# A two-layer spectral convolution kernel on eight cores: evictions of layer 1 on two engines, S products ahead of the sums, S's banks reused, 18 turns moved into layer 0, last store halved

## Chip, cores and metric

The kernel runs on all 8 cores of one Trainium2 chip, one sample of the batch of 8 on each core. The metric is the device time in microseconds (us) of the slowest core.

## What is computed

Two layers, each with a residual. `_gn` is a group norm over 32 groups of two channels; the layers keep 16 modes a side of a 2-D Fourier transform of a 256x256 image with 64 channels, mix channels by mode, and go back to the image.

```python
# layer 0
x = x + silu(irfft2(mix0(rfft2(_gn(x)))) + _gn(x) @ W_res + b_res)
# layer 1
x = x + irfftn(mix1(rfftn(_gn(x)))) + _gn(x) @ skip_kernel + skip_bias
```

## The kernel before

The image of a core lies in `tiles` as slots; a slot is one of eight columns of the image: 32 values of w, all 256 rows (two blocks of 128 partitions), 64 channels, 2 MB. There are seven slots for eight columns, so one column is parked in HBM (`x1_dram`) during layer 0 and loaded back in layer 1. `SLOT0`, `COLUMNS0` say which slot and column step 0 to 7 of layer 0 works on, `SLOT1` and `COLUMNS1` the same of layer 1.

The program is a row of stages: a first pass over x (statistics and forward transform), `mixing(0)`, `layer0_pass`, `mixing(1)`, `layer1_pass`. In each stage every engine has its own program written out by hand: a loop over a clock `t`, in which each piece of work has its step, with semaphores between the engines. Engines are strictly in order, so what stands ahead of an instruction on its engine delays it.

`layer0_pass`, steps t = 0 to 63, eight to a column: TensorE makes a chunk of 512 by the skip product (L995, from `xts`) and the inverse transform (L1007); ScalarE applies silu (L1068) and GpSimd adds it to the tile (L1102, 64 adds). VectorE takes the group statistics of the new tiles by bn_stats (`bn`, L225): `BN_AT` gives each column its steps. After the last, `last_stats` (L270 to L287) joins the statistics, then a chain between VectorE and TensorE (L345, L317, L350, ...) makes the norm of layer 1.

`layer1_pass` starts with 8 steps for S (t = -8 to -1) and then does 64 steps, four to a *unit* of the output (1 MB, 16 units, `UNITS`). In a step TensorE does 8 small matmuls of the inverse transform into one PSUM bank (L1212, called *sums* here). At the last step of a unit it adds the skip product of all four banks (L1224, called the *block*), which reads tiles that VectorE has turned by 32x32 blocks (`turn_tile`, L591; tile j, one of 64, is needed by the block of step j). Then each bank is scaled out of PSUM into `done` (an *eviction*): by ScalarE (L1244) or VectorE (L1273), as `by_dve` says, four steps later (`LAG`). SyncE stores a unit once its four evictions are done.

S is the operand of the sums, made in 32 *products*: on TensorE (L563, `s_product`; eight of them 8 matmuls of 64 columns ahead of t = 0, eight more such, then sixteen of 4 matmuls of 128), on ScalarE a half-precision high part (`s_high`, L571), on VectorE the rest (`s_split`, L578). Products 8 to 31 alternate between two banks (`Sp`), so product n waits until split n-2 is done. Layer 1's sums use six other banks (`BR`): sums t wait for eviction t-6. `S_AT` gives the steps of the products, one in nearly every step from 4 to 28; the split of a step's product comes one step later on VectorE. Before, in a step of layer 1 TensorE does sums, then the block, then the S product; VectorE does split, turn, eviction; ScalarE eviction, then high part. ScalarE does all evictions of units 0 to 7, and three of four after that.

SyncE's queue of layer 1 loads the parked column when unit 1 is done (L1186) and stores the units (L1193).

## Time and profile before

| | |
|---|---|
| time, median of 2 runs | 370.02 us (366.91 and 373.13) |
| the profiled execution | 367.87 us |
| its span, first to last instruction, slowest core (core 2) | 366.1 us; all cores 359.9 to 366.1 |
| TensorE busy | 281.1 us (77%) |
| VectorE busy | 239.8 us (66%) |
| ScalarE busy | 177.7 us (49%) |
| GpSimd busy | 91.6 us (25%) |
| moved by DMA | 87.56 MB, mean 239 GB/s |
| layer 1, from its first sums to the end | 287.9 to 366.1 us |

A profile gives for each engine its instructions with start and duration, and what ended the idle time before one. Consecutive instructions of ScalarE and VectorE overlap a little in the records: an instruction recorded with 0.68 us is followed by the next after about 0.6 us. Where the engines run back to back, the distance between starts is what an instruction costs. The granted clock is TensorE's: 1.00 is 2.4 GHz, 0.50 is 1.2 GHz.

### The profile page before, as it was taken

What the parts mean: (1) busy time and instruction counts of PE and PEld (TensorE: products, weight loads), DVE (VectorE), ACT (ScalarE), POOL (GpSimd) and SP (SyncE); (2) the same over time, 40 slices, a digit from 0 to 9 for tenths busy, and PEclk for the clock granted to TensorE, in tenths of its full rate; (3) what the DMA queues carried; (4) which work ended last, traced back from release to release, by engine and by line L of the source; (5) the groups of instructions that cost most, each with busy time, mean ns of one, the idle gap of its engine ahead of it and who ended that gap; (6) DMA issues with size and microseconds to landing.
All of it is one profiled execution on the core that took longest, in us unless ns stands there. A gap on an engine that the chain in (4) does not pass through costs nothing. (4 is left out here: it accounts for less than half of the span.)

```text
span 366.1 us, 7568 instructions; the slowest of 8 cores (359.9 to 366.1 us)
## 1 busy us (share of the span) xinstructions
PE 281.1 (77%) x2932; PEld 177.1 (48%) x2932; DVE 239.8 (66%) x790; ACT 177.7 (49%) x313; POOL 91.6 (25%) x94
## 2 busy tenths in 40 slices
PE   0559875864774597999999999968863787878992
PEld 0113421442341396978868877634423454444441
DVE  0088578937300581367889499786758778968991
ACT  1012411441300853877865655552656387866552
POOL 0000000004000024868769778930202000000000
PEclk9998968896988855999999999965897599989999
DMA  7999999999899951689885875490410039655777
GB/s 202 311 331 282 285 327 311 351 335 307 261 330 339 335 221 57 180 241 302 237 310 172 288 280 181 129 318 19 167 76 2 2 118 325 250 231 218 327 312 298
DMA packets 14232, 87.56 MB, mean 239 GB/s; under 512 B 1812, under 2 KB 2420, under 8 KB 6772
## 3 DMA queue, kind: packets, MB, share of 16 engines
q1 hardware_dynamic: 14196, 87.08, 70.3%
q8 instruction: 23, 0.38, 0.4%
q14 instruction: 13, 0.11, 0.1%
HBM read 68.20 MB, written 18.87 MB: 238 GB/s over the span
## 5 line engine op out<-in xcount | busy, mean ns | idle before, releaser
L1102 POOL TENSOR_TENSOR tiles<-tiles,act_out 128x512 f32<-128x512 f32 x64 | 80.4, 1271 | 30.2 <-ACT act_out L1068 29.7
L995 PE MATMUL Rp<-Wskip,xts 128*128 128x128 f32 x512 | 74.2, 291 | 4.1 <-PEq L599 2.8
L995 PEld LDWEIGHTS Rp<-Wskip,xts 128*128 128x128 f32 x512 | 70.8, 205 | 9.5 <-issue 4.5
L225 DVE BATCH_NORM_STATS2 bst<-tiles 128x6 f32<-128x64 f32 (+1 forms) x352 | 57.3, 241 | 8.3 <-POOL tiles L1102 8.2
L225 DVE BATCH_NORM_STATS2 rows<-tiles 128x6 f32<-128x256 f32 x128 | 42.2, 411 | 26.6 <-DMA tiles<-in_x 26.6
L578 DVE TENSOR_TENSOR S<-Sp,Sh 99x512 f16<-99x512 f32 (+1 forms) x56 | 37.7, 673 | 31.1 <-ACT Sh L571 31.0
L178 PE MATMUL Yp<-tiles,tab 128*64 128x512 f32 x128 | 38.1, 750 | 24.5 <-DMA Rt<-in_tab_r 13.0
L1068 ACT ACTIVATE act_out<-Rp,itau 128x512 f32<-128x512 f32 x64 | 43.6, 684 | 21.2 <-PE Rp L1007 20.2
L571 ACT ACTIVATE Sh<-Sp,tab 99x512 f16<-99x512 f32 (+1 forms) x56 | 38.2, 685 | 14.2 <-PE Sp L563 12.7
L591 DVE STREAM_TRANSPOSE tiles<-tiles 128x512 f32<-128x512 f32 x64 | 41.1, 681 | 0.0
L178 PEld LDWEIGHTS Yp<-tiles,tab 128*64 128x64 f32 x128 | 10.5, 170 | 50.4 <-issue 20.2
L563 PE MATMUL Sp<-D,rows 96*99 96x64 f16 (+3 forms) x320 | 27.1, 225 | 10.1 <-DVE S L578 5.7
L1224 PE MATMUL Rp<-tiles,Wskip 32*64 32x512 f32 x512 | 34.1, 644 | 0.8 <-DVE tiles L591 0.8
L465 ACT ACTIVATE xts<-Yp 128x512 f32<-128x512 f32 x16 | 9.6, 597 | 51.9 <-PE Yp L178 51.9
L1244 ACT ACTIVATE xts<-Rp,itau 128x512 f32<-128x512 f32 x38 | 24.4, 685 | 14.9 <-PE Rp L1224 14.9
L563 PEld LDWEIGHTS Sp<-D,rows 96*99 96x99 f16 (+1 forms) x320 | 23.0, 137 | 17.2 <-DVE S L578 10.9
L647 DVE TENSOR_TENSOR Ob_m<-Op_m,tab 128x512 f32<-128x512 f32 x16 | 11.1, 692 | 27.8 <-PE Op_m L837 27.7
L771 ACT ACTIVATE rows<-Ob_m 128x512 bf16<-128x512 f32 x16 | 10.1, 630 | 36.9 <-DVE Ob_m L647 36.5
L1212 PE MATMUL Rp<-G,S 93*128 93x64 f16 x512 | 23.6, 197 | 5.7 <-ACT xts L1244 3.1
L1212 PEld LDWEIGHTS Rp<-G,S 93*128 93x128 f16 x512 | 19.2, 101 | 15.1 <-issue 7.7
L1007 PE MATMUL Rp<-S,G 99*128 99x512 f16 x64 | 24.9, 395 | 1.5 <-DVE S L578 1.5
L672 POOL TENSOR_TENSOR rows<-Xall,rs_m 128x128 f32<-128x128 f32 x4 | 1.7, 422 | 85.8 <-DVE rs_m L692 85.8
(162 smaller groups left out, 288.8 us busy)
## 6 DMA issues: line engine op xcount, KB each, us to landing
tiles<-in_x SPq DMA_DIRECT2D x11, 2048.0 KB, 19.7
xts<-in_xt SPq DMA_DIRECT2D x32, 512.0 KB, 5.5
out<-xts SPq DMA_DIRECT2D x11, 1024.0 KB, 5.1
tiles<-in_fw SPq DMA_DIRECT2D x4, 2048.0 KB, 19.5
more_weights_ahead<-in_fw SPq DMA_DIRECT2D x3, 2048.0 KB, 34.9
S<-in_conv SPq DMA_DIRECT2D x6, 1024.0 KB, 7.9
out<-rows SPq DMA_DIRECT2D x5, 1024.0 KB, 4.9
xts<-in_fw SPq DMA_DIRECT2D x1, 2048.0 KB, 14.8
```

Of the source, the lines that this page charges most:

```text
L178: last = nc.tensor.matmul(bank[rows * t:rows * t + rows, :], Fh[:, hb, 0:rows], tile[:, hb].rearrange("p (w c) -> p w c", c=C)[:, wide * j ...
L225: return nc.vector.bn_stats(bst[:, st, g, :], tiles.rearrange("p t b (w c) -> p (t b w) c", c=C)[:, :, 2 * g:2 * g + 2])
L563: last = nc.tensor.matmul(bank[0:K3, width * u:width * u + width], Q16[:, o0 + u].rearrange("p a k -> p (a k)"), D16[:, P * half + w0:P * ...
L571: return nc.scalar.activation(Sh[0:K3, n % 2, :].rearrange("p (w o) -> p w o", o=o), bank[0:K3, :].rearrange("p (o w) -> p w o", o=o), ACT ...
L578: return nc.vector.tensor_tensor(S16[0:K3, half, w0:w0 + width, o0:o0 + o], bank[0:K3, :].rearrange("p (o w) -> p w o", o=o), Sh[0:K3, n % ...
L591: return nc.vector.transpose(block, block)
L995: last = nc.tensor.matmul(Rp[ch % BR][:, P * i:P * i + P], xts[:, u % XT, P * wp:P * wp + P], Wskip[:, :], start=i == 0, stop=False)
L1007: nc.tensor.matmul(Rp[t % BR][:, :], G16[0:K3, P * hb:P * hb + P], S16[0:K3, t // HC, w0:w0 + 8, :].rearrange("p w c -> p (w c)"), start=F ...
L1068: nc.scalar.activation(act_out[:, ch % AO, :], Rp[ch % BR][:, :], ACT.Silu, scale=itau[:, 0:1])\
L1102: nc.gpsimd.tensor_tensor(chunk(ch), chunk(ch), act_out[:, ch % AO, :], ALU.add).then_inc(x1_ready, 1)
L1212: nc.tensor.matmul(Rp[t % BR][:, C * wp:C * wp + C].rearrange("p (b h) -> p b h", b=HB), S16[0:K3, t // HC, w0:w0 + 2, :].rearrange("p w c ...
L1224: last = nc.tensor.matmul(Rp[(t - 3 + quadrant) % BR][C * odd:C * odd + C, :].rearrange("p (w b h) -> p w b h", w=8, b=HB), Wq[rows, k, :] ...
```

## The change

1. Layer 1's evictions of units 0 to 7: steps 1 and 3 of a unit go to VectorE, 0 and 2 to ScalarE, both ahead of the split (or high part) of their step; a unit's four are done in the first two steps after it. In units 8 to 14 all four are ScalarE's, one a step. The last unit's are split between both and each is done in two halves of 256 columns, and its store goes out in two halves of 512 KB.
2. In layer 1 the product of a step stands ahead of its sums, from step 1 on (`S1_AT`), in six steps of seven.
3. From step 32 on the sums use eight banks, with the two of S, so sums g wait for eviction g-8.
4. 16 turns move into layer 0 (`TURN_AT` there) and the two of `mixing(1)` are now tiles 16 and 17, so layer 1 has 46 turns left: six in steps 2 to 11, then one a step from 16 to 55 (tile t + 8). To make that possible the columns are reordered: layer 1 begins with columns 4 and 5, which layer 0 finishes in its steps 2 and 3. The parked column is now layer 1's step 3, not its last; it is loaded when unit 1 is done, as before, and its turns begin at step 16.
5. Layer 0's statistics of column step 2 take four steps of eight groups instead of eight steps of four.
6. Products 8 to 31 load 128 columns of weights instead of 93 or 99, in both layers (`taken`); the room of rows is 32 columns longer, with zeros.

```diff
-COLUMNS0 = (4, 5, 6, 7, 3, 0, 1, 2)
-SLOT0 = tuple(st % SLOTS for st in range(MSTEPS))
-COLUMNS1 = (0, 1, 2, 3, 7, 5, 6, 4)
-SLOT1 = (5, 6, 0, 4, 3, 1, 2, 5)
+COLUMNS0 = (6, 7, 4, 5, 3, 0, 1, 2)
+SLOT0 = (2, 3, 0, 1, 4, 5, 6, 2)
+COLUMNS1 = (4, 5, 7, 6, 3, 0, 1, 2)
+SLOT1 = (0, 1, 3, 0, 4, 5, 6, 2)
+RELOADED = 3
...
-TURNED_EARLY = 2
+TURNED_EARLY = 18
...
             K3 = 3 * Q16.shape[3]
+            taken = K3 if n < S_EARLY else P
...
-                BN_AT = {SCH * (st + 1) + 4 + i: (st, (0, HB), st, 4 * i, 4 * i + 4) for st in range(3) for i in range(SCH)}
+                BN_AT = {SCH * (st + 1) + 4 + i: (st, (0, HB), st, 4 * i, 4 * i + 4) for st in range(2) for i in range(SCH)}
+
+                TURN_AT = {SCH * (st + 1) + 8 + i: range(SCH * (st - 2) + 2 * i, SCH * (st - 2) + 2 * i + 2)
+                           for st in (2, 3) for i in range(SCH // 2)}
...
+                        for j in TURN_AT.get(t, ()):
+                            if j % SCH == 0:
+
+                                v.wait_ge(f_ready, misc.index(("h", j // SCH + 2)) + 1)
+                                v.wait_ge(bn_done, j // SCH + 3)
+                            turn_tile(j).then_inc(turned_tiles, 1)
...
+                all_banks = [*Sp, *Rp[2:], *Rp[:2]]
+
+                def bank_of(g):
+                    return Rp[g % BR] if g < HC else all_banks[(g - HC) % 8]
+
+                def before(g):
+
+                    return g - BR if g < HC else g - 8 if g >= HC + 2 else -1
+
+
+                S1_AT = {t: n for n, t in enumerate([*range(-S_EARLY, 0), *(1 + 7 * i // 6 for i in range(24))])}
+
+
+                TURN_AT = {t: j for t, j in zip([2, 3, 6, 7, 10, 11, *range(16, NCH)], range(TURNED_EARLY, NCH))}
 
 
                 def by_dve(g):
-                    return g // UC >= UNITS // 2 and g % UC == 1 or g == NCH - 1
...
+                    return g % 2 == 1 and (g < HC or g >= LAST)
...
+                def put_out_at(eng, t, dve):
+
+                    for g in range(t - t % UC - UC, t - t % UC):
+                        if 0 <= g < LAST and by_dve(g) == dve and t % UC == (g % UC // 2 if g < HC else g % UC):
+                            put_out(eng, g)
+                    if t == NCH:
+                        for part in range(2):
+                            for g in range(LAST, NCH):
+                                if by_dve(g) == dve:
+                                    put_out(eng, g, part)
...
                     for t in STEPS:
                         rows_by_dve(v, t, Qf, Q16, high, low, third, q_ready)
-                        if t - 1 in S_AT:
-                            n = S_AT[t - 1]
+                        put_out_at(v, t, True)
+                        if t - 1 in S1_AT:
+                            n = S1_AT[t - 1]
                             v.wait_ge(sh_ready, n + 1)
...
+                        if t in TURN_AT:
+                            if TURN_AT[t] == SCH * RELOADED:
+                                v.wait_ge(loaded, 16)
+                            turn_tile(TURN_AT[t]).then_inc(turned_tiles, 1)
```

What stands in TensorE's queue at the start of layer 1, before (`Sp_2` is a bank of S, the product; `S_2` and `G` make the sums, `Wskip` the block):

```order
L1212 MATMUL Rp_2<-G,S_2 128x64 x32
L1224 MATMUL Rp_2<-tiles,Wskip 64x512 x16
L1212 MATMUL Rp_2<-G,S_2 128x64 x8
L563 MATMUL Sp_2<-D,rows 93x64 x8
L1212 MATMUL Rp_2<-G,S_2 128x64 x8
L563 MATMUL Sp_2<-D,rows 93x64 x8
L1212 MATMUL Rp_2<-G,S_2 128x64 x8
L563 MATMUL Sp_2<-D,rows 93x64 x8
```

and now (L571 is the product, L1272 the sums, L1284 the block):

```order
L1272 MATMUL Rp_2<-G,S_2 128x64 x8
L571 MATMUL Sp_2<-D,rows 128x64 x8
L1272 MATMUL Rp_2<-G,S_2 128x64 x8
L571 MATMUL Sp_2<-D,rows 128x64 x8
L1272 MATMUL Rp_2<-G,S_2 128x64 x8
L571 MATMUL Sp_2<-D,rows 128x64 x8
L1272 MATMUL Rp_2<-G,S_2 128x64 x8
L1284 MATMUL Rp_2<-tiles,Wskip 64x512 x16
L571 MATMUL Sp_2<-D,rows 128x64 x8
```

Three products stand ahead of the first block that came behind it. After that the row is alike: product, sums, product, sums, and a block behind every fourth sums.

VectorE's queue in units 4 and 5 of layer 1, before (L578 the split, L591 the turn):

```order
L591 STREAM_TRANSPOSE tiles<-tiles 128x512 x2
L578 TENSOR_TENSOR S_2<-Sp_2,Sh 93x128x4
L591 STREAM_TRANSPOSE tiles<-tiles 128x512
L578 TENSOR_TENSOR S_2<-Sp_2,Sh 93x128x4
L591 STREAM_TRANSPOSE tiles<-tiles 128x512
```

and now, steps 16 to 19 (L1214 the eviction, L586 the split, L599 the turn):

```order
L1214 TENSOR_SCALAR xts<-Rp_2,itau 128x16x32
L586 TENSOR_TENSOR S_2<-Sp_2,Sh 93x128x4
L599 STREAM_TRANSPOSE tiles<-tiles 128x512
L1214 TENSOR_SCALAR xts<-Rp_2,itau 128x16x32
L586 TENSOR_TENSOR S_2<-Sp_2,Sh 93x128x4
L599 STREAM_TRANSPOSE tiles<-tiles 128x512
L586 TENSOR_TENSOR S_2<-Sp_2,Sh 93x128x4
L599 STREAM_TRANSPOSE tiles<-tiles 128x512
L586 TENSOR_TENSOR S_2<-Sp_2,Sh 93x128x4
L599 STREAM_TRANSPOSE tiles<-tiles 128x512
```

Two evictions have come into a unit's eight instructions, and the first of them stands ahead of a split.

VectorE's queue in layer 0 from the last splits to the joining of the statistics, now:

```order
L226 BN_STATS bst<-tiles 128x6 x24
L599 STREAM_TRANSPOSE tiles<-tiles 128x512 x8
L226 BN_STATS bst<-tiles 128x6 x32
L599 STREAM_TRANSPOSE tiles<-tiles 128x512 x4
L226 BN_STATS bst<-tiles 128x6 x8
L599 STREAM_TRANSPOSE tiles<-tiles 128x512 x2
L226 BN_STATS bst<-tiles 128x6 x8
L599 STREAM_TRANSPOSE tiles<-tiles 128x512 x2
L226 BN_STATS bst<-tiles 128x6 x16
```

Before, this place is one row of 92 bn_stats; the 16 turns are new in it.

## Rows read from the trace of the kernel before

**Rows 1.** Windows, layer 1 by unit: span, each engine's busy time (count), clock, DMA share, GB/s

```profile
287.90:293.00 5.10, 5.08 (x64) 2.60 (x64) 2.96 (x5) 0.00 (x0) 0.00 (x0) 0.54 0.01 3
...
314.50:320.20 5.70, 4.38 (x89) 2.73 (x82) 4.94 (x9) 4.70 (x8) 0.00 (x0) 1.00 0.47 193
320.20:327.40 7.20, 5.88 (x85) 3.33 (x82) 5.25 (x9) 4.70 (x8) 0.00 (x0) 0.76 0.53 217
...
349.80:353.10 3.30, 3.12 (x73) 1.64 (x65) 3.15 (x5) 1.84 (x3) 0.00 (x0) 1.00 0.80 325
```

**Rows 2.** Timeline of a unit in layer 1's first half: start, duration, engine, instruction [idle before]

```profile
303.74 0.54 PE L563 MATMUL Sp<-D,rows 96*93 96x64 f16 x8
...
304.32 0.68 ACT L571 ACTIVATE Sh<-Sp,tab 93x512 f16<-93x512 f32 x1 [1.14 <-PE Sp L563]
...
305.03 0.69 DVE L578 TENSOR_TENSOR S<-Sp,Sh 93x512 f16<-93x512 f32 x1 [0.96 <-ACT Sh L571]
...
305.64 0.70 DVE L591 STREAM_TRANSPOSE tiles<-tiles 128x512 f32<-128x512 f32 x1
...
305.77 0.42 PE L563 MATMUL Sp<-D,rows 96*93 96x128 f16 x4 [0.78 <-DVE S L578]
...
306.03 0.40 PE L1212 MATMUL Rp<-G,S 93*128 93x64 f16 x8
...
306.26 0.65 DVE L578 TENSOR_TENSOR S<-Sp,Sh 93x512 f16<-93x512 f32 x1
...
307.58 1.98 PE L1224 MATMUL Rp<-tiles,Wskip 32*64 32x512 f32 x32
```

**Rows 3.** Timeline of a unit in layer 1's second half

```profile
349.80 0.64 PE L1212 MATMUL Rp<-G,S 93*128 93x64 f16 x16
349.88 1.84 ACT L1244 ACTIVATE xts<-Rp,itau 128x512 f32<-128x512 f32 x3 [1.45 <-PE Rp L1224]
349.94 0.75 DVE L1273 TENSOR_SCALAR xts<-Rp,itau 128x512 f32<-128x512 f32 x1
350.61 2.48 DVE L591 STREAM_TRANSPOSE tiles<-tiles 128x512 f32<-128x512 f32 x4
350.62 0.64 PE L1212 MATMUL Rp<-G,S 93*128 93x64 f16 x16 [0.18 <-ACT xts L1244]
351.19 1.97 PE L1224 MATMUL Rp<-tiles,Wskip 32*64 32x512 f32 x32
```

**Rows 4.** Timeline: the first block of layer 1, and a row of nine turns

```profile
289.74 3.35 PE L1224 MATMUL Rp<-tiles,Wskip 32*64 32x512 f32 x32
...
330.34 5.43 DVE L591 STREAM_TRANSPOSE tiles<-tiles 128x512 f32<-128x512 f32 x9
```

**Rows 5.** DMA issues: count, size of one, median us from issue to landing

```profile
out<-xts SPq DMA_DIRECT2D x11, 1024.0 KB, 5.1
...
tiles<-x_dram SPq DMA_DIRECT2D x1, 2048.0 KB, 12.2
```

**Rows 6.** Timeline: the last evictions and the last store's issue

```profile
359.82 1.41 DVE L1273 TENSOR_SCALAR xts<-Rp,itau 128x512 f32<-128x512 f32 x2 [2.54 <-PE Rp L1224]
361.32 0.33 SPq L1193 DMA_DIRECT2D out<-xts  x1
```

**Rows 7.** Groups of the page: bn_stats of layer 0 with idle time, weight loads

```profile
L225 DVE BATCH_NORM_STATS2 bst<-tiles 128x6 f32<-128x64 f32 (+1 forms) x352 | 57.3, 241 | 8.3 <-POOL tiles L1102 8.2
L563 PEld LDWEIGHTS Sp<-D,rows 96*99 96x99 f16 (+1 forms) x320 | 23.0, 137 | 17.2 <-DVE S L578 10.9
L1212 PEld LDWEIGHTS Rp<-G,S 93*128 93x128 f16 x512 | 19.2, 101 | 15.1 <-issue 7.7
```

**Rows 8.** Timeline: the end of layer 0's statistics

```profile
250.80 0.19 DVE L317 TENSOR_SCALAR total<-Sp 128x32 f32<-128x32 f32 x1 [0.55 <-PE Sp L345]
...
251.48 0.19 DVE L320 SCALAR_TENSOR_TENSOR row_dev<-row_dev,m_p 128x32 f32<-128x32 f32 x1
...
252.80 0.64 PE L350 MATMUL Sp<-row_dev,ones 128*128 128x32 f32 x2
```

More of the change, by code:

```diff
@@ L169, in program @@
         bd = keep("bd", [1, C])
-        rows_room = keep("rows", [P, 3 * 33 * C], F16)
+        rows_room = keep("rows", [P, 3 * 33 * C + 32], F16)
         def dft_h(tile, bank, j, parts, blocks=range(HB)):
@@ L501, in program, with s_place @@
         S_EARLY = 8
+        def s_place(layer, n):
+            half, w0, width, o0 = S_OPS[n]
+            return half, (w0 if layer else 64 - w0) if half == 0 else w0, width, o0
         R2 = 2 * M
@@ L557, in s_before, with s_product @@
             return n - 3 if n < S_EARLY else max(n - 1, S_EARLY)
-        def s_product(bank, Q16, n, half):
-            _, w0, width, o0 = S_OPS[n]
+        def s_product(bank, Q16, n, layer):
+            half, w0, width, o0 = s_place(layer, n)
             K3 = 3 * Q16.shape[3]
+            taken = K3 if n < S_EARLY else P
             for u in range(CH // width):
-                last = nc.tensor.matmul(bank[0:K3, width * u:width * u + width],
-                                        Q16[:, o0 + u].rearrange("p a k -> p (a k)"),
-                                        D16[:, P * half + w0:P * half + w0 + width], start=True, stop=True)
+                last = nc.tensor.matmul(bank[0:taken, width * u:width * u + width],
+                                        rows_room[0:96, K3 * (o0 + u):K3 * (o0 + u) + taken],
+                                        D16[:, P * (1 - half) + w0:P * (1 - half) + w0 + width], start=True, stop=True)
             return last
@@ L573, in s_high, with s_split @@
                                         ACT.Copy, scale=mask[0:K3, 1 + layer:2 + layer])
-        def s_split(bank, K3, Sh, S16, n):
-            half, w0, width, o0 = S_OPS[n]
+        def s_split(bank, K3, layer, Sh, S16, n):
+            half, w0, width, o0 = s_place(layer, n)
             o = CH // width
@@ L723, in _ @@
                     if layer == 1:
-                        for j in range(TURNED_EARLY):
+                        for j in range(2 * SCH, TURNED_EARLY):
                             turn_tile(j).then_inc(turned_tiles, 1)
@@ L1150, in layer1_pass @@
                 Rp, Sp = banks("Rp", BR), banks("Sp", 2)
-                loaded = [sem(f"x1_loaded{s}") for s in range(SLOTS)]
+                loaded = sem("x1_loaded")
                 stored = [sem(f"out_stored{s}") for s in range(OU)]
@@ L1157, in layer1_pass @@
                 UC = NCH // UNITS
-                def by_dve(g):
-                    return g // UC >= UNITS // 2 and g % UC == 1 or g == NCH - 1
-                def wait_out(eng, g):
-                    by = sum(by_dve(j) for j in range(g + 1))
-                    if by_dve(g):
-                        eng.wait_ge(out_dve, by)
-                    else:
-                        eng.wait_ge(out_act, g + 1 - by)
-                def put_out(eng, g):
+                LAST = NCH - UC
+                all_banks = [*Sp, *Rp[2:], *Rp[:2]]
@@ L1173, in put_out, with wait_out @@
+                def wait_out(eng, g, part=0):
+                    mine = [j for j in range(g + 1) if by_dve(j) == by_dve(g)]
+                    count = len(mine)
+                    if g >= LAST and part:
+                        count = sum(by_dve(j) == by_dve(g) for j in range(NCH)) + sum(by_dve(j) == by_dve(g) for j in range(LAST, g + 1))
+                    eng.wait_ge(out_dve if by_dve(g) else out_act, count)
+                def put_out(eng, g, part=None):
                     u, quadrant = g // UC, g % UC
+                    wps = slice(0, 8) if part is None else slice(4 * part, 4 * part + 4)
@@ L1240, in _ @@
                     for t in STEPS:
-                        g = t - LAG
-                        if 0 <= g < NCH and not by_dve(g):
-                            to, bank = put_out(act, g)
-                            nc.scalar.activation(to, bank, ACT.Copy, scale=itau[:, 0:1]).then_inc(out_act, 1)
-                        if t in S_AT:
-                            n = S_AT[t]
+                        put_out_at(act, t, False)
+                        if t in S1_AT:
+                            n = S1_AT[t]
                             act.wait_ge(s_ready, n + 1)
```

70 lines of the change are left out of this document (34 added, 36 removed).

## The prediction

> **What bounds the kernel now.** I read the windows by unit first, then the timelines inside a unit, then waits and DMA. Nearly all of the change lies in layer 1, 78 us of the span, so the units of that layer are the measure. In its first half a unit takes 5.7 us, in its second 3.30 [rows 1]. TensorE's own work in a unit is, by the distance between starts: sums 0.24 each and 0.33 from the last sums to the block (0.57 for two, 350.62 to 351.19), block 1.91 (351.19 to 353.10, where the window ends), product 0.26 (305.77 to 306.03) [rows 1 to 3]. That is 3 x 0.24 + 0.33 + 1.91 = 2.96 us, and 4.0 with four products. So TensorE waits 1.7 us a unit in the first half and 0.3 in the second.
>
> The first half's wait is a ring: product, high part 0.58 later, split 0.71 after that, and 0.74 after the split began the product two numbers on starts [rows 2]. The reader is to see that the product at 305.77 follows the split at 305.03, not its own operand. VectorE's rhythm in the ring is one instruction in 0.61 (split, then turn) or 0.62 (turn, then split) [rows 2]. In the second half the third sums wait for the bank that ScalarE frees first, from 349.80 to 350.62 [rows 3].
>
> **First half, units 1 to 6.** By the queues printed above, TensorE's order in a unit does not change: product, sums, product, sums, block. So moving the product ahead of its sums gives nothing in the steady state. What changes is VectorE: an eviction (distance 0.67, 349.94 to 350.61, first start 0.14 after the block's end at 349.80 [rows 3]) now stands ahead of the split of the product that went before the block. That split could run beside the block; now it waits for the block's end and an eviction. Unit 4 (steps 16 to 19), counted from the end of the block before: eviction 0.14, split 0.81, turn 1.42, eviction 2.04, split 2.71, turn 3.32, split 3.94, product 24 at 3.94 + 0.74 = 4.68, then 0.26 + 0.33 + 1.91: the unit ends at 7.18. Unit 6 is the same. In unit 5 one product is missing, so the last waits for the split at 2.71: 3.45 + 2.50 = 5.95. In units 1 and 3, without turns ahead of the deciding split, it starts at 2.09 and the last product at 2.83; unit 1 has one more sums behind it, so 5.57, unit 3 5.33. In unit 2 the deciding split waits for ScalarE (eviction 0.08, high part 0.65, eviction 1.22, high part 1.79, split 2.50), so 3.24 + 2.50 = 5.74. Unit 7 has no product: its fourth sums wait for VectorE's first eviction as in rows 3, 3.30. Units 1 to 7 sum to 40.2 us. Before, from 293.0 to 333.0, they took 40.0, but that holds one fall of the clock: unit 6 took 7.20 at a granted clock of 0.76 where its neighbour took 5.70, so 1.5 [rows 1]. I charge the changed kernel with one such fall too: 41.7, a loss of 1.7. The lower end is TensorE's own 4.0 in each of six units, 27.3 (a gain of 13); the upper is two more falls, 44.7.
>
> The Trainium skill, TensorEngine Tiling (Array Packing), section PSUM Bottleneck, advises to use both ScalarE and VectorE for evacuating PSUM; by that the shared evictions would speed the half up. Here ScalarE's evictions are not what the first half waits for, so I do not follow it in the sum, and hold it as the first rival.
>
> **Unit 0.** Three products now stand ahead of its block, at half clock (0.54 over the window [rows 1]). 32 sums took 287.9 to 289.74, 0.46 each [rows 1, 4]. Three products at twice 0.26 and the wait for split 8 bring the block to 291.5. Its first 1.1 us go at half clock, the rest at full: it ends at 294.0 against 293.0. Loss 1.0, between 0 (the clock comes back earlier) and 2.
>
> **The reload.** It is issued at the end of unit 1, 294.0 + 5.6 = 299.6, and landed in 12.2 [rows 5]: 311.8. Its first turn comes 1.42 into unit 4, at 299.6 + 5.74 + 5.33 + 1.42 = 312.1. Just hidden by units 2 and 3: 0. Before, nothing waited for it, since its column was the last. Queued behind that turn are all splits of unit 4, so a late load would cost its full lateness; upper end 3.
>
> **Second half, units 8 to 15.** With eight banks the sums wait for evictions of two units ago. TensorE's own 2.96 remains: 8 x 2.96 = 23.7 against 359.7 - 333.0 = 26.7. Gain 3.0. Covers: ScalarE's four evictions (1.84 for three recorded, so 0.6 each [rows 3], 2.5 in all) and VectorE's four turns of 0.60 (5.43 for nine [rows 4]) fit into 2.96. The stores must keep up: 1 MB each 2.96 us where now it is 1 MB each 3.30 at a DMA share of 0.80 [rows 1]; share 0.89. A store lands in 5.1 [rows 5], so 2.5 + 0.4 + 5.1 = 8.0 after its block, and its buffer is wanted 3 x 2.96 + 0.1 = 9.0 after it: 1 us to spare. Lower end of the gain 0.
>
> **The end.** Block's end 359.7, store issued 361.32, end 366.1: 4.8 for 1 MB [rows 6]. The halved evictions are not in the trace: between 0.34 (half of 0.67) and 0.67 each; I take 0.4. First halves are out at 1.0, second at 1.8. The last 512 KB take between 2.4 (half) and 4.8 from 1.9: end 4.3 to 6.7 after the block, against 6.4. I take 5.9, a gain of 0.5 (2.1 to -0.3).
>
> **Layer 0.** 16 turns of 0.60 are 9.6 us; VectorE's bn_stats waited 8.2 us for GpSimd's adds [rows 7], nearly all behind the place of the turns. The turns fill these and leave 1.4. Then L317 had 0.55 to spare, and L350 on TensorE starts at 252.80 while its operand was there at 251.67 [rows 8]: 1.1 more. So 1.4 are covered by 1.6: 0. If a turn beside GpSimd costs its recorded 0.70 [rows 2], 11.2 - 8.2 - 1.6 = 1.4 show. The two turns of the mixing change tile only: 0. bn_stats of step 2 in four steps delay the last split by 0.8, which its half of S needs only steps later: 0. Weight loads of 128 columns: 101 ns against 137 [rows 7]; eight sums are recorded with 0.40, a product of eight with 0.54 [rows 2]. Eight products in layer 0 gain at most 1.1; some of it meets the next wait for `xts`. I take 0.4 (0 to 1.1), and nothing for those of four. In layer 1 they hang on the splits: 0.
>
> **Sum.** +1.0 (unit 0) + 1.7 (units 1 to 7) - 3.0 (second half) - 0.5 (end) - 0.4 (layer 0) = -1.2 us. The profiled execution took 367.87, so 366.7. The runs shown have their median at 370.02, but they are 366.91 and 373.13; the sum stands near the lower one. About 2% (7.4 us) is what a measurement of this kernel can tell from no change.
>
> **Rivals.**
> A. The evictions on two engines and the early product do free TensorE: units 1 to 6 fall towards 4.8, halfway to TensorE's 4.0. For it: ScalarE is relieved of 16 evictions. Against: the ring hangs on VectorE, which gets them. 6 x 4.8 + 3.3 = 32.1 against 40.2: 366.7 - 8.1 = 358.6.
> B. Slower than before: TensorE works 4.0 of 7.2 us in units 4 and 6 where it worked 4.0 of 5.7, and its clock falls once in each besides the one counted. The one fall seen came in a half with such waits, none in the second half, where it works without a pause [rows 1]. Price 1.5 each: 366.7 + 3.0 = 369.7, 1.8 slower than before. It decides from two falls more than before; with one it is 368.2, still slower by 0.3.
> In words of the skill (TensorE: Matmul & The Clock Gate, section Part 1: The HAM clock gate) the throttled state is the default and activity releases it. By that rule B would hold; the trace agrees as far as its one fall goes.
> C. The reload is late by 3 us, with the stores of units 0 to 2 beside it: 369.7.
> D. The stores do not keep up, the second half stays at 3.30: 366.7 + 3.0 = 369.7.
> E. The turns in layer 0 show: 366.7 + 1.4 = 368.1.
> F. The second half is right, and the two-engine evictions do not cost what I say because splits and turns overlap more than their starts show: units 4 and 6 at 6.2, 364.7.
>
> **Chances.** Forecast 0.40, F 0.15, A 0.10, B 0.20, C 0.05, D 0.06, E 0.04. A is faster by over 2% in most of its width (0.08). Slower by over 2% needs B, C and D together: 0.03. Within 2%: 0.89. Range: 362.5 to 370.5; it leaves out A's far end and B with C or D.
>
> **What would show it.** Windows by unit: units 4 and 6 at about 7.2, 5 at 6.0, 1 to 3 between 5.3 and 5.8, 8 to 14 at 2.96 with no wait of sums for evictions. The first block begins near 291.5 minus any shift of layer 0. The turn of tile 24 waits for the load by less than 1 us. In layer 0 the last L317 is no later behind the last add. Units 4 and 6 under 6 us would make the forecast wrong (A); a half clock in two or more units would be B; units 8 to 14 at 3.3 D.

## The result and the profile after

The changed kernel takes 382.56 us (median of 11 runs, 377.9 to 394.35) where the kernel before takes 371.49 on the same chip (10 runs): ratio 1.0288, 95% interval 1.022 to 1.0356. It is slower, and lies outside the forecast of 366.7 and its range. In some executions, whatever the kernel, the cores of one die run longer at a lower granted clock: every ratio here leaves these out, and of the traces below only e1's is such a one, its second die 1% longer. The profiled execution took 381.71 us, its span 379.8 on core 3; all cores 372.1 to 379.8, where before had 359.9 to 366.1.

I cut each core's timeline into stages: up to the first instruction of VectorE in layer 0; layer 0 up to the first that applies layer 1's norm; mixing, up to layer 1's first sums; half 1 (units 0 to 7) and half 2 (8 to 15), each up to the end of its last block; the end. Means over the eight cores, in us, here for all kernels of the study:

| kernel | start | layer 0 | mixing | half 1 | clock in it | half 2 | end | span |
|---|---|---|---|---|---|---|---|---|
| before | 122.8 | 129.5 | 31.2 | 46.8 | 0.875 | 26.7 | 6.3 | 363.2 |
| after | 121.6 | 134.5 | 31.8 | 54.7 | 0.746 | 23.5 | 9.2 | 375.3 |
| e1_small_turns | 121.6 | 128.4 | 31.6 | 55.0 | 0.744 | 23.5 | 9.1 | 369.1 |
| e2_split_first | 122.0 | 135.0 | 31.6 | 47.0 | 0.853 | 23.5 | 8.7 | 367.7 |
| e3_act_evicts | 121.7 | 134.7 | 31.4 | 45.7 | 0.844 | 24.6 | 8.4 | 366.4 |
| e5_sums_twice | 123.1 | 136.8 | 31.7 | 53.3 | 0.87 | 23.6 | 9.4 | 377.9 |
| e6_buffers | 122.3 | 135.8 | 31.2 | 56.0 | 0.725 | 23.5 | 9.7 | 378.4 |
| e7_stats_first | 122.2 | 131.7 | 31.8 | 54.5 | 0.75 | 23.5 | 9.4 | 373.3 |
| e10_evict_only | 122.5 | 129.5 | 31.3 | 55.4 | 0.794 | 28.8 | 6.4 | 373.9 |
| e8_eight_banks | 121.5 | 129.7 | 31.2 | 47.7 | 0.858 | 23.6 | 8.3 | 361.9 |
| e9_banks_wide_buffers | 122.1 | 129.9 | 31.5 | 45.6 | 0.883 | 23.5 | 8.5 | 361.1 |
| e11_half_stores | 121.1 | 135.1 | 32.2 | 54.9 | 0.744 | 23.5 | 6.5 | 373.3 |

The mean of e3 in half 2 holds two cores at a granted clock of 0.81, at 27.6; its other six have 23.5 or 23.6. After against before: half 1 +7.9 (unit 0 +1.9, units 1 to 7 +6.0), layer 0 +5.0, the end +2.9, half 2 -3.2, start and mixing -0.6 together: +12.0. Three places, then. These are single executions: the same code of layer 0 stands in six rows with 134.5 to 136.8, that of half 1 in five with 54.5 to 56.0 and, unchanged, in two with 46.8 and 47.7.

**Half 1.** Windows of the changed kernel, core 3: span, busy time of PE, PEld, DVE, ACT, POOL (count), granted clock, DMA share, GB/s. The rows are units 0 to 7, unit 11, and what lies behind the last block:

```profile
289.60:296.80 7.20, 6.98 (x90) 3.96 (x91) 2.49 (x4) 2.05 (x3) 0.00 (x0) 0.50 0.01 2
296.80:304.70 7.90, 7.18 (x94) 4.01 (x92) 5.16 (x8) 3.25 (x6) 0.00 (x0) 0.50 0.33 135
304.70:312.10 7.40, 6.09 (x90) 3.15 (x90) 4.50 (x7) 3.76 (x7) 0.00 (x0) 0.74 0.84 238
312.10:319.00 6.90, 5.61 (x78) 2.65 (x78) 3.24 (x5) 3.18 (x6) 0.00 (x0) 0.75 0.85 353
319.00:328.20 9.20, 6.90 (x82) 3.64 (x81) 6.19 (x10) 3.89 (x7) 0.00 (x0) 0.67 0.28 116
328.20:335.60 7.40, 5.89 (x78) 3.07 (x79) 5.63 (x10) 3.29 (x6) 0.00 (x0) 0.73 0.35 144
335.60:344.70 9.10, 6.68 (x82) 3.42 (x82) 6.16 (x10) 3.79 (x6) 0.00 (x0) 0.69 0.29 117
344.70:348.30 3.60, 3.60 (x68) 2.24 (x69) 3.54 (x6) 1.29 (x3) 0.00 (x0) 0.81 0.03 14
357.10:360.00 2.90, 2.90 (x65) 1.54 (x66) 2.90 (x6) 2.43 (x4) 0.00 (x0) 1.00 0.89 350
371.80:379.70 7.90, 0.01 (x1) 0.00 (x0) 1.66 (x4) 1.97 (x5) 0.00 (x0) 0.81 0.69 282
```

No unit of 0 to 6 is at full clock; before, one of units 1 to 7 fell, in the same view of core 2 [rows 1]. Over all cores 36 of the 56 blocks of units 1 to 7 are recorded with 2.8 us or more, 16 before. Core 3, which ended last, has six of its seven. The two units in 9.2 and 9.1 are 4 and 6. Unit 4 inside, timeline of core 3 (start, duration, engine, instruction, [idle before]; L1214 eviction, L586 split, L571 product, L1284 block):

```profile
318.90 0.40 PE L571 MATMUL Sp<-D,rows 96*128 96x128 f16 x4
319.06 0.75 DVE L1214 TENSOR_SCALAR xts<-Rp,itau 128x512 f32<-128x512 f32 x1 [3.69 <-PE Rp L1284]
319.73 0.68 DVE L586 TENSOR_TENSOR S<-Sp,Sh 93x512 f16<-93x512 f32 x1
320.32 0.70 DVE L599 STREAM_TRANSPOSE tiles<-tiles 128x512 f32<-128x512 f32 x1
...
320.46 0.40 PE L571 MATMUL Sp<-D,rows 96*128 96x128 f16 x4 [0.93 <-DVE S L586]
...
320.95 0.71 DVE L1214 TENSOR_SCALAR xts<-Rp,itau 128x512 f32<-128x512 f32 x1
321.58 0.68 DVE L586 TENSOR_TENSOR S<-Sp,Sh 93x512 f16<-93x512 f32 x1
...
322.31 0.61 PE L571 MATMUL Sp<-D,rows 96*128 96x128 f16 x4 [1.22 <-DVE S L586]
...
322.80 0.65 DVE L586 TENSOR_TENSOR S<-Sp,Sh 93x512 f16<-93x512 f32 x1
...
323.50 0.61 PE L571 MATMUL Sp<-D,rows 96*128 96x128 f16 x4 [0.16 <-DVE S L586]
...
324.47 3.72 PE L1284 MATMUL Rp<-tiles,Wskip 32*64 32x512 f32 x32
```

From the last block's end at 318.96 the deciding split begins at 3.84 and product 24 at 4.54; the prediction had 3.94 and 4.68. The ring is as forecast. What is not forecast stands in the durations of PE: the same product is recorded with 0.40 at 320.46 and with 0.61 at 322.31, after waits of 0.93 and 1.22, and the block that follows takes 3.72, not 1.98 [rows 2]. The clock fell inside the waits and the block paid.

**Layer 0.** The timeline around `row_stats` (joins the statistics of the columns so far, L243 to L254). Before, core 2, not shown yet; windows that end at different times cut the group of five at L247, so its first one and all five both have a row:

```profile
214.02 1.28 POOL L1102 TENSOR_TENSOR tiles<-tiles,act_out 128x512 f32<-128x512 f32 x1
214.13 1.27 DVE L247 TENSOR_TENSOR bst<-bst,mean_p 128x64 f32<-128x64 f32 x1
...
214.13 1.84 DVE L247 TENSOR_TENSOR bst<-bst,mean_p 128x64 f32<-128x64 f32 x5
216.01 0.61 DVE L251 TENSOR_TENSOR bst<-bst 128x320 f32<-128x320 f32 x1
216.66 0.60 DVE L252 SCALAR_TENSOR_TENSOR bst<-bst 128x320 f32<-128x320 f32 x1
```

After, core 3, one line further down in the code, first as VectorE's and GpSimd's groups:

```profile
213.86 0.73 DVE L244 TENSOR_REDUCE mean_p<-bst 128x32 f32<-128x320 f32 x1
214.62 1.01 DVE L245 TENSOR_SCALAR mean_p<-mean_p 128x32 f32<-128x32 f32 x1
215.66 4.00 DVE L248 TENSOR_TENSOR bst<-bst,mean_p 128x64 f32<-128x64 f32 x5
219.69 1.72 DVE L252 TENSOR_TENSOR bst<-bst 128x320 f32<-128x320 f32 x1
221.45 1.56 DVE L253 SCALAR_TENSOR_TENSOR bst<-bst 128x320 f32<-128x320 f32 x1
223.04 0.60 DVE L255 TENSOR_REDUCE m_p<-bst 128x32 f32<-128x320 f32 x1
223.67 24.38 DVE L226 BATCH_NORM_STATS2 bst<-tiles 128x6 f32<-128x64 f32 x192
...
213.09 6.18 POOL L1113 TENSOR_TENSOR tiles<-tiles,act_out 128x512 f32<-128x512 f32 x5 [1.74 <-ACT act_out L1079]
219.68 4.46 POOL L1113 TENSOR_TENSOR tiles<-tiles,act_out 128x512 f32<-128x512 f32 x3 [0.41 <-ACT act_out L1079]
```

then one by one:

```profile
215.55 1.27 POOL L1113 TENSOR_TENSOR tiles<-tiles,act_out 128x512 f32<-128x512 f32 x1
215.66 1.26 DVE L248 TENSOR_TENSOR bst<-bst,mean_p 128x64 f32<-128x64 f32 x1
216.78 1.27 POOL L1113 TENSOR_TENSOR tiles<-tiles,act_out 128x512 f32<-128x512 f32 x1
216.82 1.33 DVE L248 TENSOR_TENSOR bst<-bst,mean_p 128x64 f32<-128x64 f32 x1
218.00 1.27 POOL L1113 TENSOR_TENSOR tiles<-tiles,act_out 128x512 f32<-128x512 f32 x1
218.05 1.61 DVE L248 TENSOR_TENSOR bst<-bst,mean_p 128x64 f32<-128x64 f32 x3
```

Each small operation ends when GpSimd's add beside it does; once the last of five adds is over at 219.27, the rest of the group is through in 0.4 us. So the mean of 0.37 that the group shows before was never an operation's cost: there the first of five waits 1.27 out beside an add, and four take 0.57 in GpSimd's pause. What costs the time is how many adds the row meets. Eight turns ahead of it have moved it out of the pause (211.35 to 213.09 here) under five adds in a row. L244 to L253 end at 223.04, 9.2 us after the reduce's start (4.7 in the lines of before), and the two 128x320 operations take 1.72 and 1.56 where they took 0.61 and 0.60. The 24.38 us of bn_stats behind have no wait any more, where the groups before showed 8.3 of idle time [rows 7]: the turns did fill that. Two cores of the same execution are a check: on cores 6 and 7 the row falls into the pause, the five operations at L248 take 0.84 and 0.83, the row 4.1, and layer 0 is 131.8 and 133.0, where the other six have 134.0 to 137.8. After the last add VectorE is 13.0 us behind when it begins to join the statistics, 8.3 before (means of the cores).

**The end.** Timeline of core 3 around the last block's end (371.80), VectorE, ScalarE and SyncE's queue:

```profile
372.20 1.57 ACT L1216 ACTIVATE xts<-Rp,itau 128x256 f32<-128x256 f32 x4
372.21 1.66 DVE L1214 TENSOR_SCALAR xts<-Rp,itau 128x256 f32<-128x256 f32 x4 [7.50 <-DMA out<-xts]
372.32 0.33 SPq L1246 DMA_DIRECT2D out<-rows  x1
373.19 1.67 SPq L1246 DMA_DIRECT2D out<-xts  x2
```

The halved evictions cost 0.41 each (1.66 for four), as taken; the second halves are out 2.1 after the block, where I had 1.8. But unit 14's store is only issued at 372.32, and after the block the core still moves 282 GB/s for 7.9 us, 2.2 MB [last window above]. A store of units 9 to 13 takes 6.6 us from issue to landing (median of all cores, 5.2 to 7.4) where it took 5.5 (4.4 to 6.4), and the last one, 512 KB, takes 5.4 to 7.2; before, the last whole MB took 4.0 to 4.6. In the second half the DMA share is 0.89 at 353 GB/s, and 1 MB each 2.94 us asks for 357, so this is nearly what is asked for. Behind the last block there are stretches in which the DMA engines are busy throughout and move very different amounts. Windows of core 3 (the half, then two us behind it), then of core 2:

```profile
348.30:371.80 23.50, 23.50 (x512) 12.52 (x511) 16.41 (x28) 17.79 (x30) 0.00 (x0) 1.00 0.89 353
374.00:376.00 2.00, 0.00 (x0) 0.00 (x0) 0.00 (x0) 0.00 (x0) 0.00 (x0) 1.00 0.98 403
```

```profile
367.60:369.60 2.00, 0.00 (x0) 0.00 (x0) 0.00 (x0) 0.00 (x0) 0.00 (x0) 0.75 1.06 244
```

What makes the second kind slow is not shown by any run here.

### The profile page after: what moved, and what is told of

The parts are those of the page before. It is cut to its first block and busy times, and to the rows that moved or that the text cites. A ratio compares the mean times of both kernels' runs of the same rounds, so it can differ in the third digit from the quotient of the medians.

```text
span 379.8 us, 7581 instructions; the slowest of 8 cores (372.1 to 379.8 us)
## 1 busy us (share of the span) xinstructions
PE 289.5 (76%) x2932; PEld 179.0 (47%) x2932; DVE 249.8 (66%) x802; ACT 174.7 (46%) x306; POOL 92.4 (24%) x94
## 5 line engine op out<-in xcount | busy, mean ns | idle before, releaser
L586 DVE TENSOR_TENSOR S<-Sp,Sh 99x512 f16<-99x512 f32 (+1 forms) x56 | 37.9, 678 | 23.0 <-ACT Sh L579 22.9
L179 PE MATMUL Yp<-tiles,tab 128*64 128x512 f32 x128 | 33.5, 671 | 25.1 <-DMA Rt<-in_tab_r 13.2
L1284 PE MATMUL Rp<-tiles,Wskip 32*64 32x512 f32 x448 | 43.3, 828 | 0.0
L599 DVE STREAM_TRANSPOSE tiles<-tiles 128x512 f32<-128x512 f32 x64 | 40.6, 678 | 0.2
L571 PE MATMUL Sp<-D,rows 96*128 96x128 f16 (+3 forms) x320 | 27.5, 233 | 15.1 <-DVE S L586 9.8
L571 PEld LDWEIGHTS Sp<-D,rows 96*128 96x128 f16 (+2 forms) x320 | 21.6, 126 | 28.0 <-DVE S L586 11.7
L179 PEld LDWEIGHTS Yp<-tiles,tab 128*64 128x64 f32 x128 | 9.4, 151 | 47.5 <-DMA tiles<-in_x 17.1
L466 ACT ACTIVATE xts<-Yp 128x512 f32<-128x512 f32 x16 | 9.6, 597 | 47.7 <-PE Yp L179 47.7
L655 DVE TENSOR_TENSOR Ob_m<-Op_m,tab 128x512 f32<-128x512 f32 x16 | 11.1, 692 | 28.9 <-PE Op_m L845 28.8
L1216 ACT ACTIVATE xts<-Rp,itau 128x512 f32<-128x512 f32 (+1 forms) x28 | 17.0, 657 | 20.3 <-PE Rp L1284 20.3
L1214 DVE TENSOR_SCALAR xts<-Rp,itau 128x512 f32<-128x512 f32 (+1 forms) x16 | 10.3, 667 | 22.7 <-PE Rp L1284 15.2
L1272 PE MATMUL Rp<-G,S 93*128 93x64 f16 x448 | 22.1, 207 | 2.1 <-DVE S L586 2.1
L1272 PEld LDWEIGHTS Rp<-G,S 93*128 93x128 f16 x448 | 19.1, 108 | 7.1 <-issue 2.4
```

The source lines that it names most:

```text
L179: last = nc.tensor.matmul(bank[rows * t:rows * t + rows, :], Fh[:, hb, 0:rows], tile[:, hb].rearrange("p (w c) -> p w c", c=C)[:, wide * j ...
L571: last = nc.tensor.matmul(bank[0:taken, width * u:width * u + width], rows_room[0:96, K3 * (o0 + u):K3 * (o0 + u) + taken], D16[:, P * (1 ...
L586: return nc.vector.tensor_tensor(S16[0:K3, half, w0:w0 + width, o0:o0 + o], bank[0:K3, :].rearrange("p (o w) -> p w o", o=o), Sh[0:K3, n % ...
L599: return nc.vector.transpose(block, block)
L1272: nc.tensor.matmul(bank_of(t)[:, C * wp:C * wp + C].rearrange("p (b h) -> p b h", b=HB), S16[0:K3, t // HC, w0:w0 + 2, :].rearrange("p w c ...
L1284: last = nc.tensor.matmul(bank_of(t - 3 + quadrant)[C * odd:C * odd + C, :].rearrange("p (w b h) -> p w b h", w=8, b=HB), Wq[rows, k, :], ...
```

## The experiments

**e2_split_first**: the changed kernel, the split ahead of the eviction on VectorE.

```diff
-                        put_out_at(v, t, True)
                         if t - 1 in S1_AT:
...
                             s_split(s_bank(Sp, Rp[4:], n), K3, 1, Sh, S16, n).then_inc(s_done, 1)
+                        put_out_at(v, t, True)
```

> The changed kernel, but in layer 1 VectorE does the split of a step ahead of its eviction. The first half of layer 1 takes 46.8 us before (mean of the cores) and 54.5 in the changed kernel. Theory (the eviction ahead of the split stalls the ring, TensorE pauses and its clock falls in every unit): the split runs beside the block, the waits shorten by some 0.8 us a unit and the clock falls less often: first half 46 to 50. Rival (the load of VectorE, eight to ten instructions a unit, is what fills the half, in whatever order): 53 to 55.

Measured: ratio 1.0035 (0.9983 to 1.0087), half 1 47.0 against 54.7. One window over units 1 to 7, e2 core 2, then the changed kernel's core 3:

```profile
293.00:331.50 38.50, 29.15 (x554) 17.15 (x555) 33.83 (x55) 21.88 (x35) 0.00 (x0) 0.95 0.59 223
```

```profile
296.80:348.30 51.50, 41.96 (x559) 22.18 (x557) 34.42 (x55) 22.45 (x36) 0.00 (x0) 0.69 0.44 165
```

VectorE and ScalarE do the same work in the same time; two instructions have changed places, and on these cores the stretch is 13.0 us shorter, with the clock at 0.95. Over all cores units 1 to 7 take 39.9 us in the mean against 47.6, with 14 blocks of 56 at 2.8 us or more. Unit 0 stays as long as it was, 7.1.

**e3_act_evicts**: the changed kernel, all evictions of units 0 to 7 on ScalarE, one a step.

```diff
-                    return g % 2 == 1 and (g < HC or g >= LAST)
+                    return g % 2 == 1 and g >= LAST
...
-                        if 0 <= g < LAST and by_dve(g) == dve and t % UC == (g % UC // 2 if g < HC else g % UC):
+                        if 0 <= g < LAST and by_dve(g) == dve and t % UC == g % UC:
```

> The changed kernel, but all evictions of units 0 to 14 are ScalarE's, one a step, as before the change in its first half; turns, banks and product order stay changed. Theory (evictions on VectorE stall the ring and with it the clock): first half of layer 1 at 45 to 48 us, below or like the kernel before (46.8), clock over it 0.88 or more. Rival (order of the product or the bunched turns from step 16 do it): 52 to 55, clock 0.75.

Measured: ratio 1.0056 (1.0006 to 1.0106), half 1 45.7, clock in it 0.844 where 0.88 or more was expected (it holds the two cores at 0.81). The split of evictions over two engines is not needed for anything in this half.

**e10_evict_only**: the kernel before, and only its first half's odd evictions on VectorE, ahead of the split, with a unit's four evictions in the first two steps after it. The cut diff leaves out the same change of steps on ScalarE.

```diff
-                    return g // UC >= UNITS // 2 and g % UC == 1 or g == NCH - 1
+                    return g // UC >= UNITS // 2 and g % UC == 1 or g == NCH - 1 or g < HC and g % 2 == 1
...
+                        for g in due(t):
+                            if by_dve(g) and g < HC:
+                                to, bank = put_out(v, g)
+                                nc.vector.tensor_scalar(to, bank, itau[:, 0:1], None, ALU.mult).then_inc(out_dve, 1)
                         if t - 1 in S_AT:
```

> The kernel before with one part of the change alone: in units 0 to 7 the evictions of steps 1 and 3 go to VectorE, ahead of the split of their step, and a unit's four are done in two steps; in the second half their steps stay. Turns, banks, product order and stores as before. Theory (this part stalls the ring, and the clock falls with it): first half of layer 1 from 46.8 to 54 us or more (VectorE has 32 turns here against 22), mean clock over it from 0.87 to under 0.78. Rival (it needs the moved product or the bunched turns as well): 47 to 50.

Measured: ratio 1.0291 (1.0215 to 1.0368), half 1 55.4 against 46.8, clock 0.794 (expected under 0.78), 33 blocks of 56 fallen. This part alone, put into the kernel before, is enough to make the half as long as the whole change makes it. The sum is not the same: here all of it, 8.7, lies in units 1 to 7, which have ten turns more, and unit 0 is as before (5.1). Half 2 also grew, by 2.1; all of this lies in unit 8 (5.6 against 3.6), whose block takes 3.0 to 3.4 on six cores.

**e5_sums_twice**: the changed kernel, each of the sums of half 1 done twice. It adds work to TensorE to tell the ring's own length from the clock. (A first form of it, e4_sums_twice, with the same expectation, left no measurement.)

```diff
-                            for wp in range(8):
+                            for again in range(1 if t < HC else 0, -1, -1):
+                                for wp in range(8):
...
+                                                     start=bool(again) or wp == 0, stop=bool(again))
```

> The changed kernel, but TensorE does the eight matmuls of the sums twice in steps 0 to 31 (same result): 0.24 us more work in each step, 7.7 in all. Theory (pauses let the clock fall, and the half clock makes up most of the loss in the first half of layer 1, 54.5 us as the mean of the cores): TensorE is busier, the clock falls less, and this half gets SHORTER in spite of the work, 48 to 52. Rival (the ring of splits and evictions sets the time, the clock only follows): 56 to 62.

Measured: ratio 1.0351 (1.0277 to 1.0426), clock 0.87, half 1 53.3: shorter than after's 54.7 with eight more matmuls in every step, but outside both ranges, so neither theory had the size. 16 of 56 blocks have 2.8 us or more. The mean mixes falls and ring; core 5 has the ring alone, window over units 1 to 7:

```profile
303.10:345.10 42.00, 34.30 (x780) 23.17 (x780) 34.67 (x56) 22.44 (x36) 0.00 (x0) 1.00 0.54 206
```

At full clock throughout they last 42.0 us. Units 2 to 6 are each 0.23 longer there than a unit at full clock of the changed kernel (distances between blocks of 5.96, 5.49 and 7.28 against 5.73, 5.26 and 7.05 in the trace of after), unit 1 is 0.49 longer and unit 7 0.59 (5.99 and 3.88 against 5.50 and 3.29). Taking this off leaves 39.8. The prediction's ring sums to 40.2.

**e1_small_turns**: the changed kernel, but each of layer 0's 16 turns moves 32 columns of 512 (the tiles' turn is left out so far). Nothing else is changed.

```diff
-                            turn_tile(j).then_inc(turned_tiles, 1)
+                            some = tiles[:, SLOT1[j // SCH], j // 2 % 2, 2 * CH * (j // 4 % 2) + CH * (j % 2):2 * CH * (j // 4 % 2) + CH * (j % 2) + 32]
+                            nc.vector.transpose(some, some).then_inc(turned_tiles, 1)
```

> The changed kernel, but each of the 16 turns in layer 0 treats 32 of its 512 columns (so these tiles reach layer 1 unturned: that part of the work is left out). Layer 0 takes, as the mean of the cores, 129.5 us in the kernel before and 134.5 in the changed one, from VectorE's first rows instruction to the modes of the next layer. Theory: the turns push VectorE's row statistics (5.3 us before) into a stretch in which GpSimd adds, and there the same instructions take 9.8; with short turns layer 0 goes back to 129 to 130.5, the row statistics to under 6. Rival: the reordered columns and their loads make layer 0 longer; then it stays at 134. Whole time: 4 to 5 us less than the changed kernel by the theory, the same by the rival. The first half of layer 1 stays at 54 us either way.

Measured: ratio 1.0116 (1.0035 to 1.0198), layer 0 128.4 against 134.5 after and 129.5 before. That is below the 129 to 130.5 expected (six cores 127.1 to 127.8, two 130.6 and 131.7). So the turns' time costs 6.1, and the rest of the change in layer 0 (weights of 128 columns, fewer steps of bn_stats, other columns first) seems to gain 1.1. One execution does not settle so small a gain, and e9 below has the weights without it.

**e7_stats_first**: the changed kernel with the turns 8 to 15 six steps later, behind `row_stats`.

```diff
+                TURN_AT = {t + 6 * (t >= 40): js for t, js in TURN_AT.items()}
```

> The changed kernel, but in layer 0 the turns of tiles 8 to 15 come behind VectorE's row statistics instead of in front of them; nothing is left out. Row statistics take 5.3 us before and 9.8 in the changed kernel. Theory (row statistics are slow where GpSimd adds at the same time, and the turns pushed them there): they start 5 us earlier, partly in GpSimd's pause, and take 5 to 7.5; layer 0 131 to 133 against 134.5. Rival (it is the 9.6 us of turns alone that layer 0 cannot hide): 134 to 135.

Measured: ratio 1.0258 (1.0182 to 1.0333), layer 0 131.7: 2.8 less than after. The same operations, e7 core 3 on VectorE, are as before again:

```profile
208.21 0.45 DVE L245 TENSOR_SCALAR mean_p<-mean_p 128x32 f32<-128x32 f32 x1
208.70 1.84 DVE L248 TENSOR_TENSOR bst<-bst,mean_p 128x64 f32<-128x64 f32 x5
210.58 0.62 DVE L252 TENSOR_TENSOR bst<-bst 128x320 f32<-128x320 f32 x1
```

With as many turns, 131.7 - 128.4 = 3.3 remain: what of the turns nothing covers. Both differences are of single executions and good to about 1 us.

**e6_buffers**: the changed kernel; units 8 to 13 are put out into finished slots of `tiles`, so no eviction of half 2 waits for an old store there.

```diff
+                done = [tiles[:, SLOT1[u // 2 - 3], u % 2] if 8 <= u < 14 else room3[u % 3] for u in range(UNITS)]
...
-                    wait_past(eng, stored[u % OU], 16 * (u // OU))
+                    if not 8 <= u < 14:
+                        wait_past(eng, stored[u % OU], OLD.get(u, 16 * (u // OU)))
```

> The changed kernel, but units 8 to 13 are evicted into tile slots that layer 1 has finished with, so no eviction of the second half waits for an older store. The changed kernel has 23.5 us from the end of unit 7's block to the end of unit 15's, and 9.2 from there to the end of the span (26.7 and 6.3 before). Theory A (the three buffers bound: the last evictions wait for old stores): the tail falls to 6 to 7, the whole by 2 to 3. Theory B (the stores themselves, 1 MB each 2.95 us, are more than the DMA engines write, so that a backlog is left at the end): half and tail stay at 23.5 and 8.5 to 9.2.

Measured: ratio 1.0343 (1.0272 to 1.0414), the end 9.7 against 9.2, a little over the range of theory B. Half 2 and the end, e6 core 3:

```profile
345.60:369.10 23.50, 23.50 (x512) 12.52 (x511) 16.46 (x28) 18.21 (x30) 0.00 (x0) 1.00 0.92 349
369.10:378.40 9.30, 0.00 (x1) 0.00 (x0) 1.66 (x4) 1.57 (x4) 0.00 (x0) 0.76 0.76 251
```

Waits for buffers (7.50 in the timeline above) are not what makes the end long. The half moves 349 GB/s with them or without, which is nearly the 357 that its stores ask for; the stores of units 9 to 13 take 7.0 (median).

**e11_half_stores**: the changed kernel, the stores of units 8 to 14 write the first half of their columns only; the other half of this output is left out.

```diff
+                            if UNITS // 2 <= u < UNITS - 1:
+                                some = slice(0, UNIT // 2)
                             sp.dma_start(to[:, some], done[u % OU][:, some]).then_inc(stored[u % OU], 16)
```

> Edit: the changed kernel, but the stores of units 8 to 14 write only the first half of their columns (this part of the output is left out). Theory (the stores' own bytes set the end): behind the last block 4 to 6 us instead of 9.2, half 2 stays at 23.5 to 23.7, so the kernel takes 3 to 5 us less than the changed kernel, and its ratio to before falls from 1.029 to 1.015 to 1.021. Rival (the end hangs on the last unit's evictions, on VectorE and ScalarE in halves, and on the fixed cost of a store, not on the bytes): it stays above 8.3 us and the ratio above 1.025. The first half stays at 54 to 55 us by both.

Measured: ratio 1.0148 (1.009 to 1.0206), the end 6.5. It is half a microsecond over the range, but clearly the theory's side; half 1 stays (54.9). Core 7:

```profile
347.50:371.10 23.60, 23.58 (x519) 12.60 (x512) 16.58 (x28) 18.23 (x31) 0.00 (x0) 1.00 0.58 225
371.10:376.50 5.40, 0.00 (x0) 0.00 (x0) 1.66 (x4) 1.56 (x4) 0.00 (x0) 0.95 0.73 292
```

Bytes make the end long: with 225 GB/s moved in the half, less is still under way when the last block ends, and 5.4 us are left, 6.5 in the mean, where I had forecast 5.9.

**e8_eight_banks**: the kernel before with the eight banks of half 2 alone.

```diff
+                def bank_of(g):
+                    return Rp[g % BR] if g < HC else all_banks[(g - HC) % 8]
...
-                            if t >= BR:
-                                wait_out(pe, t - BR)
+                            if before(t) >= 0:
+                                wait_out(pe, before(t))
```

> Edit: the kernel before, with the eight banks of the second half alone (from step 32 on the sums wait for eviction g-8); nothing else is changed. Theory (the stores set the end of the second half): a unit there falls from 3.30 to 2.95 us, so the half falls from 26.7 to about 23.8 (mean over the cores), and what lies behind the last block grows from 6.3 to 8.5 to 9.2; both together stay at 32.5 to 33.2, and the kernel's time stays within 0.5% of that of before. Rival (as in my prediction: the eight banks are worth the whole 3.0 us, and the longer end of the changed kernel comes from its halved last store and shared last evictions): behind the last block it stays at 6.3 to 7, and the kernel is faster by 2.3 to 3 us (ratio 0.992 to 0.994).

Measured: ratio 0.9923 (0.9885 to 0.9962). Half 2 falls by 3.1, the end grows by 2.0; in sum 31.9, between the two expectations. So two thirds are given back and 1.1 us stay. The last store is the one of before, a whole MB issued at 1.57 or a little later, and takes 5.6 to 7.0 instead of 4.0 to 4.6. Half 1, with code that is not changed, has 22 fallen blocks for 16 and 0.9 more. The ratio reads like the rival's 0.992; 1.1 us of 370 would be 0.997, just outside its interval. The trace decides on the mechanism, and what else the timed runs hold stays open. Core 2, half 2 and the end:

```profile
328.70:352.30 23.60, 23.55 (x515) 12.57 (x512) 21.78 (x36) 15.36 (x26) 0.00 (x0) 1.00 0.87 338
352.30:361.20 8.90, 0.00 (x0) 0.00 (x0) 1.41 (x2) 1.23 (x2) 0.00 (x0) 0.73 0.65 248
```

**e9_banks_wide_buffers**: e8 with the 128-column weights and e6's room for stores; evictions, turns and products as before.

```diff
+            taken = K3 if n < S_EARLY else P
...
+                done = [tiles[:, SLOT1[u // 2 - 3], u % 2] if 8 <= u < 14 else room3[u % 3] for u in range(UNITS)]
```

> Edit: the kernel before, with the eight banks of the second half, the weights of 128 columns, and room for the stores of units 8 to 13 in finished tiles, so that no eviction there waits for an old store; evictions, turns and products as before. A candidate for a version that beats both. Theory (the stores' own rate sets the end): half 2 and what lies behind it stay at 32.5 to 33.2 in sum, and only the weights' gain in layer 0 (about 1 us of its 129.5) shows: ratio 0.995 to 1.0. Rival (evictions that wait for old stores set the end): the sum falls to 30.5 and the ratio to 0.987 to 0.992.

Measured: ratio 0.9873 (0.9803 to 0.9942), 368.62 us against 372.76. That is better than both kernels, by less than the 2% that I count as faster. Half 2 and the end are 32.0 in sum (theory 32.5 to 33.2, rival 30.5), no shorter than e8's 31.9, so the room brought nothing. Layer 0 did not fall (129.9), so the theory's 1 us is not where it said. In half 1 a unit at full clock is 5.62 where e8's are 5.75 and 5.84, and half 1 is 45.6 against 47.7. Units 1 to 7 at full clock sum to 37.7 against 38.4, so 0.7 of these 2.1 are the weights' and the rest goes with fewer falls, 15 against 22. A ratio of e9 to e8 was not measured, and their intervals overlap.

## Why the prediction was wrong

In means over the cores against the terms of the sum: unit 0 +1.9 (forecast +1.0), units 1 to 7 +6.0 (+1.7), half 2 -3.2 (-3.0), the end +2.9 (-0.5), layer 0 +5.0 (-0.4), start and mixing -0.6 (0). Three terms failed, by 5.4 (layer 0), 4.3 (units 1 to 7) and 3.4 (the end); each of the first two alone leads out of the range.

**Ring of half 1: right in order and size.** Unit 4 to 0.14 us on its last product; in core 0's trace unit 2, at full clock, lasts 5.75 (302.97 to 308.72, forecast 5.74); a full-clock unit 4 or 6 is 7.05 from block to block (7.18). Sum at full clock 39.8 by e5, forecast 40.2; before it is 38.4.

**"I charge the changed kernel with one such fall too": the step that failed in half 1.** It took the number of falls over from before, though the same paragraph had made TensorE wait 3.2 us in units 4 and 6 where it had waited 1.7. Core 3 had a fall in six of units 1 to 7, and they took 51.4 us, forecast 41.7 and upper end 44.7. Over the cores it was 4.5 falls in the mean, before 2.0; core 2, from which the one fall was read, is one of three with a single one. Rival B named the mechanism and put it at two falls more; it was 2.5 in the mean and five on core 3. Its price was small too: a full-clock unit of 5.26 takes 6.95 with a fall, one of 7.05 takes 8.9, so 1.7 to 1.9, not 1.5. For units 1 to 7, e2, e3 and e10 fix the cause to one place, the eviction ahead of the split; e5 shows that most of the loss is clock. By the Trainium skill, TensorE: Matmul & The Clock Gate, section Part 1: The HAM clock gate, activity releases the throttle. e5 agrees: more matmuls, a clock of 0.87 instead of 0.746, and a shorter half. The other rule weighed there, evictions on both engines, gained nothing here: half 1 is 54.7 with them, 47.0 with them behind the split (e2), 45.7 without them (e3).

**Unit 0.** Its block starts 3.50 after the first sums, as said (3.6). It then runs wholly at half clock (0.50 in the window) and unit 0 lasts 7.2 against 5.1: loss 2.1 (1.9 in the mean), forecast 1.0, upper end 2. The forecast let the clock come back 1.1 us into the block. Every kernel with three products ahead of the block has 7.1 to 7.2 there, and 8.2 with the doubled sums; those without have 5.0 to 5.2.

**Half 2: right.** 2.94 to 2.95 between blocks, 23.5 in all, forecast 2.96 and 23.7.

**The reload: right.** It is issued at 304.83 and takes 10.3, and the first turn behind it, at 320.32, follows its split without a wait. A slower half 1 gave it more time than the forecast did.

**The end: mis-sized.** "A store lands in 5.1, its buffer is wanted 9.0 after: 1 us to spare" and "the last 512 KB take between 2.4 (half) and 4.8" took a store's latency over from a kernel whose stores stood further apart. With 1 MB each 2.95 us they took 6.6 instead of 5.5, unit 14's was issued behind the last block, and the last 512 KB left at 2.05 to 2.95 and took 5.4 to 7.2. The end is 9.2 in the mean (8.0 on core 3), forecast 5.9. That it is the bytes is shown by e11; why they move more slowly at some times than at others stays open. Rival D had said that stores might not keep up, but let TensorE wait for them: in fact the half is short and the bill comes behind its last block. Half 2 and the end are 33.0 before and 32.7 after.

**Layer 0: wrong by mechanism.** "The turns fill these and leave 1.4; covered by 1.6: 0" counted durations and held them fixed. It cost 5.0: 3.3 of turns that show and 2.8 because the row statistics were moved under GpSimd's adds (e7), less 1.1 gained (e1). Rival E had 1.4. The 0.4 taken for the wider weights did not show in layer 0 (e9: 129.9), and they were worth 0.7 in layer 1, where the prediction had put 0. By the Trainium skill, SBUF — State Buffer, section Who interferes with whom, a VectorE instruction with two SBUF inputs contends with a GpSimd instruction that reads SBUF, the port pair that they share is an exclusive lock, and tensor_reduce never contends. The trace agrees: operations at L248 recorded with 1.26 to 1.33 end with the adds beside them, and the reduces of 0.73 and 0.60 are as fast as in e7.
